# Token routing of a mixture-of-experts tail moved per batch into the attention loop, with the last batch routed from raw tokens

### Which function is being tuned?

```python
x = x + self_attention(layernorm(x))            # 4 batches x 256 tokens, width 256
x = x + latent_cross_attention(layernorm(x), ctx)   # 16 heads, 1601 keys of width 64 per batch
# ffn on h = layernorm(x), 1024 tokens
scores = softmax(h @ gate_w.T)                  # 16 experts
topk_w, topk_idx = top_k(scores, 2)             # weights not renormalised
y = sum over the two chosen e of topk_w * (silu(h @ w_gate[e]) * (h @ w_up[e])) @ w_down[e]   # inner width 176
y = y + (silu(h @ shared_gate) * (h @ shared_up)) @ shared_down                               # inner width 352
x = x + y
```

### What does the change do?

- Batches 0 to 2 are each normalised in the loop (one stretch on VectorE at step 7 of groups 5, 9 and 13) and then routed in small steps spread over 14 steps of the loop: transposes, logits, top two, weights, row numbers. Their scatters are issued in the loop too, those of batch 2 right after its last step.
- So that rows can be placed before the counts are known, every expert gets its own region of 1024 rows in the sorted buffer; a running count per expert (`seen`) starts at the region's base. The first row of each expert tile is computed at the end and read into registers, by TensorE (expert) and by the DMA queue's engine (row).
- The last batch is still routed after the loop. Its logits come from tokens that are not normalised, with gate weights from which the mean over the width is taken off; the scale of the normalisation enters in the exponent only.
- `max` and `max_index` of VectorE find the top two, in place of two rounds of maximum, compare and rank.
- The last group's row sums are added up by TensorE in PSUM (`add_up_last`) from three parts, without the two last additions on VectorE.
- Of the eight shared tiles, five stay ahead of the experts and three follow them; then come the additions of the gathered rows.

```diff
@@ -281,8 +313,24 @@
         s_fin = sem("s_fin")
         s_out = sem("s_out")
 
-        LN3_AT = (13, 7)
         PROJECT_AT = 8
+        LOGITS_AT = [KT * g + 8 for g in (2 * UNITS - 1, 3 * UNITS - 1, G - 2)]
+        TURN, LOGITS, TOP_0, TOP_1, SHIFT, ONEHOT, PICK_SUM, EXPS, WEIGHTS, RANK, HITS, SLOTS, SEEN = (
+            -3, 0, 1, 2, 5, 6, 7, 7, 8, 10, 11, 12, 13)
+        CENTER = 3 * UNITS + 1, 5
+        SCATTER_AT = {2: 0, 6: 1, 10: 2, KT: 3}
+
+        def norms(g, kt):
+            return g >= UNITS and g % UNITS == 1 and kt == 7
+
+        def routes(g, kt, step):
+            return KT * g + kt - step in LOGITS_AT
+
+        def routed(g, kt, step):
+            return LOGITS_AT.index(KT * g + kt - step)
+
+        def scatters(g, kt):
+            return g > 2 * UNITS and g % UNITS == 1 and kt in SCATTER_AT
...
+                    load("late", lc, late_c)
+                if 1 <= g <= 8:
+                    for e in (2 * g - 2, 2 * g - 1):
+                        load("blank", sorted_x[e * REGION:(e + 1) * REGION, :], blank[e * REGION:(e + 1) * REGION, :])
+                if g == 8:
+                    load("blank", sorted_x[E * REGION:SORTED, :], blank[E * REGION:SORTED, :])
...
+            sp.wait_ge(s_tab, 1)
+            rows = [sp.value_load(tab[0:1, 1, t:t + 1], min_val=0, max_val=SORTED - P) for t in range(4)]
             sp.wait_ge(s_xsc, 16 * TOPK * TT)
             for t in range(NT):
                 if t >= XR:
                     landed(t - XR)
-                sp.dma_start(xring[:, t % XR, :], sorted_x[t * P:(t + 1) * P, :]).then_inc(ld_xt[t % XR], 16)
+                sp.dma_start(xring[t % XR], sorted_x[bass.ds(rows[t], P), :]).then_inc(ld_xt[t % XR], 16)
+                if t + 4 < NT:
+                    rows.append(sp.value_load(tab[0:1, 1, t + 4:t + 5], min_val=0, max_val=SORTED - P))
...
+            def add_up_last():
+                g, n = G - 1, KT * G - 1
+                pe.wait_ge(s_hit, B - 1)
+                pe.wait_ge(s_addD, ADDS_D * G - 1)
+                for r in range(2):
+                    mm(ps[64 * r:64 * r + 64, 3, :], ones64[:, :], accD[:, g % 2, r * 512:r * 512 + 512], start=True, stop=False)
+                for r in range(2):
+                    mm(ps[64 * r:64 * r + 64, 3, :], ones64[0:LAST, :], probs[0:LAST, n % 4, r * 512:r * 512 + 512],
+                       start=False, stop=False)
+                pe.wait_ge(s_addP, ADDS_P * G)
+                for r in range(2):
+                    last = mm(ps[64 * r:64 * r + 64, 3, :], ones64[:, :], accP[:, r * 512:r * 512 + 512], start=False, stop=True)
+                last.then_inc(s_sum, 1)
+
...
+            def turn_tokens(b, bank):
+
+                pe.wait_ge(s_xn, 5 + b)
+                for k in range(KD):
+                    for t in range(2):
+                        last = nc.tensor.transpose(ps[:, bank, (2 * k + t) * P:(2 * k + t + 1) * P],
+                                                   xs[b][:, 0, t, k * P:(k + 1) * P], ident[:, :])
+                last.then_inc(s_l3, 1)
+
+            def router(b, bank):
+
+                pe.wait_ge(s_x3, b + 1)
+                if b == 0:
+                    arrived(pe, "gate")
+                for t in range(2):
+                    for k in range(KD):
+                        last = mm(ps[:, bank, t * E:(t + 1) * E], x3T[b][:, k, t * P:(t + 1) * P], gate_sb[:, k * E:(k + 1) * E],
+                                  start=k == 0, stop=k == KD - 1)
+                last.then_inc(s_lg, 1)
...
+            def router_raw(bank):
+
+                pe.wait_ge(s_rawT, 1)
+                for t in range(2):
+                    for k in range(KD):
+                        last = mm(ps[:, bank, t * E:(t + 1) * E], xraw[:, k, t * P:(t + 1) * P], gate_c[:, k, :],
+                                  start=k == 0, stop=k == KD - 1)
+                last.then_inc(s_lg, 1)
+
+            def row_numbers(b, bank):
+
+                pe.wait_ge(s_pick, b + 1)
+                o = ps[:, bank, 0:2 * E]
+                mm(o, before_m, picked[b], start=True, stop=False)
+                mm(o[:, 0:E], ones_m, seen[:, :], start=False, stop=False)
+                mm(o[:, E:2 * E], ones_m, seen[:, :], start=False, stop=False)
+                last = mm(o[:, E:2 * E], ones_m, picked[b][:, 0, :], start=False, stop=True)
+                if b == B - 1:
+                    for n, a in enumerate((seen[:, :], picked[b][:, 0, :], picked[b][:, 1, :])):
+                        last = mm(ps[0:1, bank, 4 * E:5 * E], ones_m[:, 0:1], a, start=n == 0, stop=n == 2)
+                last.then_inc(s_rows, 1)
+
...
+                    if routes(g, kt, TURN):
+                        pe.wait_ge(s_rec, g)
+                        turn_tokens(routed(g, kt, TURN), 3)
+                    if routes(g, kt, LOGITS):
+                        router(routed(g, kt, LOGITS), 3)
+                    if routes(g, kt, RANK):
+                        pe.wait_ge(s_rec, g)
+                        row_numbers(routed(g, kt, RANK), 3)
+                    if (g, kt) == CENTER:
+                        pe.wait_ge(s_rec, g)
+                        gate_sums(3)
...
+            add_up_last()
             shared_up(0)
-            pe.wait_ge(s_exp, 2 * KT * G)
-            project_context(B - 1, 0)
-            shared_up(1)
+            shared_half(1, 0)
+            project_context(B - 1, 3)
+            shared_half(1, 1)
+            turn_raw(3)
             shared_turn(0)
-            shared_up(2)
+            router_raw(3)
+            shared_half(2, 0)
             shared_turn(1)
+            row_numbers(B - 1, 3)
+            shared_half(2, 1)
             shared_down(0)
-            transpose_tokens(1)
+            shared_down(1)
             shared_up(3)
             shared_turn(2)
-            shared_down(1)
-            router(1)
-            shared_up(4)
+            pe.wait_ge(s_cnt, 1)
+            pe.wait_ge(s_hit, B)
+            turn_tokens(B - 1, 3)
+            shared_half(4, 0)
             shared_turn(3)
+            shared_half(4, 1)
             shared_down(2)
-            shared_up(5)
+            shared_down(3)
             shared_turn(4)
...
             for t in range(NT + 2):
                 if t < NT:
                     expert_up(t)
+                if 4 <= t + 4 < NT:
+                    experts.append(pe.value_load(tab[0:1, 0, t + 4:t + 5], min_val=0, max_val=E - 1))
                 if 1 <= t < NT + 1:
                     turn_hidden(t - 1)
                 if t >= 2:
                     expert_down(t - 2)
                 if t + 2 < NT:
                     turn_rows(t + 2)
+            shared_up(5)
+            shared_up(6)
+            shared_turn(5)
+            shared_half(7, 0)
+            shared_down(5)
+            shared_turn(6)
+            shared_half(7, 1)
+            shared_down(6)
+            shared_turn(7)
+            shared_down(7)
 
...
+            def router_exp(b):
+                act.wait_ge(s_neg, b + 1)
+                for t in range(2):
+                    by = lnw[:, 4, t:t + 1] if b == B - 1 else 1.0
+                    acts(all_exp[b][:, t, :], logit[b][:, t, :], ACT.Exp, bias=shift_by[b][:, t:t + 1], scale=by,
+                         accum_out=exp_sum[b][:, t:t + 1])
+                    last = acts(top_exp[b][:, t, :], top[b][:, t, 0:TOPK], ACT.Exp, bias=shift_by[b][:, t:t + 1], scale=by)
+                last.then_inc(s_rexp, 1)
+
             for g in range(G):
                 for kt in range(KT):
...
             read_context(G - 1)
-            tokens_turned(0)
             estimate(G - 1)
+            nc.scalar.preload_act_table_set("silu_and_others")
             shared_silu(0)
-            ln_estimate(5)
             shared_silu(1)
+            nc.scalar.preload_act_table_set("natural_log_exp_and_others")
+            raw_turned(3)
+            ln_estimate(4 + B - 1)
             shared_turned(0)
+            shared_turned(1)
+            router_exp(B - 1)
+            nc.scalar.preload_act_table_set("silu_and_others")
             shared_silu(2)
-            shared_turned(1)
-            tokens_turned(1)
             shared_silu(3)
             shared_turned(2)
-            act.wait_ge(s_rsub, 1)
-            acts(rt[:, 1, :, :], rt[:, 0, :, :], ACT.Exp).then_inc(s_rexp, 1)
-            for t in range(4, TT):
-                shared_silu(t)
-                shared_turned(t - 1)
-            shared_turned(TT - 1)
+            tokens_turned(B - 1, 3)
...
+            def scatter(b, i):
+                c, t = divmod(i, 2)
+                if b == 0 and i == 0:
+                    pool.wait_ge(loads["blank"], 16 * (E + 1))
+                pool.wait_ge(s_xs, b + 1)
+                pool.wait_ge(s_slot, b + 1)
+                nc.gpsimd.indirect_dma_start(sorted_x, bass.IndirectOffsetOnAxis(ap=slot[:, b, c, t:t + 1], axis=0),
+                                             xs[b][:, c, t, :], None).then_inc(s_xsc, 16)
 
```

(221 more changed lines are left out.)

305 lines of the change are left out of this document (131 added, 174 removed).

### Where does the old version spend its time?

The page is one execution under the profiler, slowest core; times in us unless marked ns, Lnnn a source line. Parts: engine busy times, 40 slices in busy tenths (PEclk is TensorE's granted clock), DMA queues, the critical chain, the costliest instruction groups (busy, mean ns, idle before and its releaser), DMA issues.

```text
span 873.3 us, 10196 instructions
## 1 busy us (share of the span) xinstructions
PE 798.6 (91%) x3588; PEld 440.0 (50%) x3588; DVE 493.7 (57%) x698; ACT 385.2 (44%) x753; POOL 428.6 (49%) x218
## 2 busy tenths in 40 slices
PE   5999897999999999999999999999799998649992
PEld 3688443444445444444544444454344366527771
DVE  4247764766765677676567767646775244202223
ACT  2334434555452556545255554525354544114441
POOL 5100039657548474664767557555566810433331
PEclk9999998999999999999999999999899999969996
DMA  9420370000000000000000000000000060143315
GB/s 297 117 98 1 139 295 0 1 1 1 1 20 1 1 1 1 1 0 20 1 30 1 1 1 1 1 1 1 0 1 1 0 265 1 52 137 104 104 50 174
DMA packets 14626, 41.95 MB, mean 48 GB/s; under 512 B 2384, under 2 KB 8912, under 8 KB 14256
## 3 DMA queue, kind: packets, MB, share of 16 engines
q1 hardware_dynamic: 12320, 35.12, 11.9%
q0 software_dynamic: 2256, 6.18, 1.9%
HBM read 34.00 MB, written 11.32 MB: 52 GB/s over the span
## 4 chain that ended last, share of the span: by engine, by line
PE 82%; DVE 5%; ACT 4%; POOL 3%; issue 3%; DMA 2%; SPq 0%; ACTq 0%; POOLq 0%; DVEq 0%
PE ps L433 21%; PE ps L418 14%; PE ps L421 10%; PE ps L463 8%; PE ps L783 4%; PE ps L449 3%; PE ps L601 3%; PE ps L804 3%; ACT big L850 2%; DVE mxp L1182 2%; PE ps L509 2%; POOL sorted_x L1118 2%; PE ps L477 2%; PE ps L680 1%; POOL big L1070 1%
## 5 line engine op out<-in xcount | busy, mean ns | idle before, releaser
L850 ACT ACTIVATE big<-ps 128x512 f32<-128x512 f32 (+1 forms) x416 | 225.5, 593 | 260.0 <-PE ps L421 248.8
L1182 DVE TENSOR_REDUCE mxp<-ps 128x1 f32<-128x804 f32 x256 | 246.1, 991 | 100.4 <-PE ps L465 100.2
L1070 POOL TENSOR_TENSOR big<-big 128x1024 f32<-128x1024 f32 x96 | 252.0, 2625 | 76.3 <-ACT big L850 70.5
L433 PE MATMUL ps<-big,kvn 128*64 128x512 f32 (+1 forms) x832 | 203.0, 606 | 0.0
L418 PE MATMUL ps<-arr 128*128 128x512 f32 (+1 forms) x416 | 187.8, 451 | 12.1 <-ACT big L850 12.1
L421 PE MATMUL ps<-arr 128*128 128x512 f32 (+1 forms) x416 | 166.0, 399 | 0.2 <-DMA arr<-mrow 0.2
L1066 POOL TENSOR_TENSOR big<-big 128x1024 f32<-128x1024 f32 x16 | 38.1, 2384 | 208.3 <-ACT big L850 208.3
L418 PEld LDWEIGHTS ps<-arr 128*128 128x128 f32 (+1 forms) x416 | 77.0, 185 | 88.1 <-ACT big L850 48.0
L463 PE MATMUL ps<-arr 64*128 64x402 f32 x256 | 96.2, 421 | 10.8 <-DVE mxp L1182 9.0
L463 PEld LDWEIGHTS ps<-arr 64*128 64x128 f32 x256 | 42.2, 186 | 116.3 <-issue 78.0
L433 PEld LDWEIGHTS ps<-big,kvn 128*64 128x64 f32 (+1 forms) x832 | 49.8, 136 | 95.4 <-issue 78.9
(11 more groups left out here) (161 smaller groups left out, 809.2 us busy)
## 6 DMA issues: line engine op xcount, KB each, us to landing
wgu_sb<-in_wgu SPq DMA_DIRECT2D x1, 5632.0 KB, 16.7
big<-in_wdn SPq DMA_DIRECT2D x1, 4096.0 KB, 12.7
sorted_x<-in_blank SPq DMA_DIRECT2D x1, 3999.0 KB, 25.0
big<-sorted_x SPq DMA_DIRECT2D x31, 129.0 KB, 2.3
big<-in_wq SPq DMA_DIRECT2D x4, 512.0 KB, 18.2
big<-in_wo SPq DMA_DIRECT2D x4, 512.0 KB, 5.3
big<-placed_y SPq DMA_DIRECT2D x8, 256.0 KB, 4.7
kraw<-in_ctxk SPq DMA_DIRECT2D x4, 416.0 KB, 6.3
```

Source lines behind the costliest of these rows:

```text
L433: last = mm(ps[64 * r:64 * r + 64, 2, :], kvn[0:m, (g // UNITS) % 2, kt, :], probs[0:m, n % 4, r * 512:r * 512 + 512], start=kt == 0, stop ...
L850: acts(probs[0:m, n % 4, half * 512:half * 512 + 512], ps[0:m, half, :], ACT.Exp).then_inc(s_exp, 1)
L1070: nc.gpsimd.tensor_tensor(accP, accP, probs[:, n % 4, :], ALU.add).then_inc(s_addP, 1)
L1182: V.reduce_max(mxp[:, t, half:half + 1], ps[:, 4 + 2 * half:6 + 2 * half, 0:CW], AX.XY).then_inc(s_mrd, 1)
```

### What were the times without the change?

| | |
|---|---|
| median of 3 runs | 875.26 us (875.01 to 883.25) |
| the profiled execution | 875.13 us, span 873.3 us |
| mean granted TensorE clock | 0.968 of full speed |
| busy: PE, VectorE, ScalarE, GpSimd | 91%, 57%, 44%, 49% |
| chain that ended last, by engine | PE 82%, VectorE 5%, ScalarE 4%, GpSimd 3%, issue 3%, DMA 2% |

### What was predicted before the run?

TensorE was taken to bound the loop, and TensorE first, then the scatters, the stretch before the experts. Terms: 36 - 2 - 10 = 24 us gain, giving 851 us, range 841 to 864.

### What happened to the run time?

The edit saved 2.9% of the run time.

| | before | changed |
|---|---|---|
| median | 879.15 us (875.01 to 883.25, 4 runs, three of them those shown above) | 851.03 us (849.30 to 853.32, 4 runs) |
| ratio to before | 1 | 0.9713, 95% interval 0.9669 to 0.9757 |
| profiled execution, its span | 875.13 us, 873.3 us | 851.67 us, 849.9 us |

The change makes the kernel 2.9% faster. The spans of the two profiled executions differ by 23.5 us, and the trace says where. A stretch is measured from start to start: the loop runs from its first exponentials to its last ones (ScalarE, line 850 before, 964 after), the gap from there to the first expert tile on TensorE, and so on.

A forecast was written before the change was run, and what follows sets the result against it.

The forecast's parts named there:

- The stretch between the loop and the experts: From loop's end to first expert tile: four scatters and five shared tiles left, experts start near 741, 36 us earlier.
- The three shared tiles behind the experts: After the expert tiles: 12 us of TensorE, but it has almost nothing to do there, so they cost 1 to 2 us.
- The row sum on TensorE: Last group's row sums: gains nothing, since its third part waits for GpSimd.
- The step that failed: In the loop: three batches' routing and normalisation make it some 10 us longer.
- TensorE's own work: In the loop: three batches add about 2.6 us of TensorE each, 8 us.
- VectorE's small steps: In the loop: small VectorE steps cost perhaps 3 us more.
- The three normalisations: In the loop: half-size, each holds TensorE 2 us, about cancelling today's one of four token tiles at 5.31 us.
- Registers loaded between the expert tiles: Between expert tiles, in the case for a slower kernel: register reads cost 0.4 us each, 12 us in its sum.
- the prediction's case for a slower kernel: VectorE steps, normalisations and register reads add about 72 us, less 5 and 34, ending near 908 us; slower: chance 0.03.

### Why the prediction came out right, and which step of it did not

The forecast was 851.0 us (841 to 864), and 851.03 us were measured. The main cause is as forecast: the stretch between the loop and the expert tiles fell from 79.8 to 40.8 us, because 12 of the 16 scatters and three of the eight shared tiles left it, while the loop grew by 12.6 us and the end by 1.9.

- The stretch between the loop and the experts, forecast 36 us shorter, became 39.0 us shorter. With all 16 scatters put back behind the last batch's routing the stretch grew by 10.0 us, and the expert tiles behind the pause by 2.4 us. With all eight shared tiles put back ahead of the experts it grew by 12.8 us. The prediction named both and was right that TensorE would be the one to set the start: the last scatter had been issued at 743.6 us, and TensorE came to the experts at 752.7.
- The routing of the last batch from raw tokens, which the prediction gave no time of its own, is worth 6.1 us of that stretch: with the last batch normalised first the stretch was 46.9 us. TensorE then stood idle 2.1 us longer, and the rest came of half the clock (0.50) that it was granted behind that. If the three prices simply add up, which no run shows, 10 of the 39 us remain; fewer tokens are routed there, and in the kernel before TensorE also idled through the scatters (busy for 3.52 of the 20 us from 760 to 780).
- The three shared tiles behind the experts, forecast at 1 to 2 us, cost 1.9 us over before. (The prediction dates the last weighing 855.37 us; that is the one ahead of it, and the last starts at 856.24 us.) Put back ahead of the experts, they shortened the last stretch by 2.9 us, against the 12.8 us that they cost there.
- The row sum on TensorE, forecast to gain nothing, gained nothing: 5.7 us from the last exponentials to the logarithm of the sum with either way. The reason forecast, that its third part waits for GpSimd, was wrong: GpSimd was done at 714.98 us, and TensorE reached the third part at 717.72 us, busy until then with the context products and the first two parts.
- The step that failed is the loop, forecast about 10 us longer. It grew by 12.6 us, which looks close, but that is luck: two errors hide in it. The routing costs 19.5 us there, twice the forecast (18.0 to 21.3 in the three kernels that were run with this same loop); and 6.9 us came back from a part of the change that the prediction did not look at. That part is the blank fill of the sorted buffer, which moved from the loop's first group to later ones. Before, the 4 MB fill was issued just ahead of the second batch's context rows, which then took 26.5 us to land; GpSimd waited 11.05 us for them, ScalarE 6.07 us for GpSimd, and TensorE 4.4 us for ScalarE. With the fill alone moved in the kernel before, the rows landed after 13.9 us, the first group took 34.6 in place of 41.5 us, and the kernel 0.992 of its time. The Trainium skill's page "DMA: Bandwidth & Descriptors", section "Queues, rings and completion order", says that each DMA engine takes up descriptors in the order of its ring. The landing times agree: the fill was issued at 101.78 us and landed 25.0 us later, the rows were issued at 102.43 us and landed behind it.
- Within the loop, the terms were mis-sized. TensorE's own work was put at 2.6 us a batch, a figure that no run shows; transposes and logits lengthened their groups by 1.0 to 1.6 us, 4.0 in all, and the row numbers theirs by 0.3 where no maxima run beside them (group 15). VectorE's small steps were put at 3 us; the groups with row numbers and weights beside maxima (8 and 12) became 6.6 us longer. The three normalisations were to cancel the one that they replace, by half the work each. They added 8.4 us: the one of group 13 was as long with two tiles as with four before (42.2 and 42.1 us), and those of groups 5 and 9 added 3.9 and 4.4 us. These sums and 0.5 us in other groups make up the 19.5.
- A normalisation costs more than half of the one before for two reasons. The first is that VectorE's additions and scalings of SBUF tiles stand still while GpSimd adds, and the price is the rest of GpSimd's addition however small they are. Two scalings of 128x256 took 2.78 us beside one of GpSimd's additions and 0.73 us after the loop; the four before the change took 3.40 us, one collision too. Taking the normalisation apart into single steps did not help: its three groups together became 1.2 us longer, and operations on 128x2 numbers took 2.33 and 2.27 us in place of 0.16. With the scaling on ScalarE the loop was 9.1 us shorter and the kernel took 844.86 us. VectorE's own time in those two scalings, 0.73 us, would have given back 2 us in three normalisations; the three groups gave back 7.3 us, so it is the collision that costs. Of these, 5.3 came from group 13, which took 40.4 to 42.2 us in the kernels with its old form, so 3.6 at least.
- The second reason is ScalarE, which waits in order for VectorE's variance before it goes on with the exponentials: 9.0 us in the three normalisations, 2.5 us in the one before the change. Groups 5 and 9 kept 3.0 and 3.4 us with the scaling on ScalarE, and their step 7, in which it waits, was 2.5 and 2.6 us longer than before. With ScalarE's part moved one step on, that step of group 5 took 1.70 us as before the change. A kernel with both remedies was not run, and what the transposes, logits and row numbers cost was not settled piece by piece.
- The row numbers show the same collision without a run of their own. In group 8, VectorE's timeline and then GpSimd's and TensorE's, in the changed kernel:

```profile
416.08 2.29 DVE L1368 SCALAR_TENSOR_TENSOR big<-big 128x512 f32<-128x512 f32 x1
...
418.30 2.79 DVE L1334 TENSOR_REDUCE mxp<-ps 128x1 f32<-128x804 f32 x3
```

```profile
415.45 2.38 POOL L1213 TENSOR_TENSOR big<-big 128x1024 f32<-128x1024 f32 x1
```

```profile
419.33 0.44 PE L518 MATMUL ps<-arr 64*128 64x402 f32 x1 [1.77 <-DVE mxp L1334]
```

An operation that takes 0.69 us after the loop and 0.8 to 1.1 us in the loop's other groups, group 12 apart, takes 2.29 here, in the time of GpSimd's addition; two small operations of the router had just gone ahead of it. The step in question (step 5) is 2.9 us longer than before in groups 8 and 12; that this alone makes it so was not tried.

### What carries over to other kernels?

Work that is taken off the critical stretch pays there by what ends last in it: here scatters and shared tiles each had to go, and either put back cost 10 to 12 us. Work that is added to a full loop is not to be priced by the lengths of its instructions: look at which engine runs beside each new one, and read the same instruction's length in a quiet place for comparison. And a total that agrees with its forecast proves none of the terms; here a loss of 19.5 us and a gain of 6.9 that nobody had looked for made up a term of 12.6 forecast at 10.

### What was not expected of the hardware?

A VectorE operation that reads and writes SBUF can wait inside itself for GpSimd: the trace shows it as one long busy instruction, not as idle time. The operations on 128x2 numbers took 2.33 us when they fell into an addition of GpSimd, 0.16 us otherwise. The batch statistics (0.74 us beside GpSimd, 0.75 after the loop) and the maxima that read PSUM (0.99 us in the mean, beside an addition of GpSimd or alone) were not touched by it. The Trainium skill's page "SBUF — State Buffer", section "Who interferes with whom", states this as a lock: a VectorE instruction with two SBUF inputs, or one in a two-port mode, shares a pair of ports with GpSimd, and whichever comes second stands still for the other's whole instruction. The traces here agree, for `tensor_tensor` with two SBUF inputs (2.33 us) and for `tensor_scalar` (2.27 us).

Registers loaded between the expert tiles, which the prediction's case for a slower kernel had at 0.4 us each, a figure that no run shows, cost nothing that shows. With them 31 tiles took 77.2 us at full clock, and 78.8 us in two kernels whose mean granted clock over the tiles was 0.98; without them they took 78.7 us in the kernel before, at 0.98 too. What does stand in the chain is 1.35 us of issue between the last shared tile and the first expert tile (751.39 us), where the program has TensorE load its first four registers; what it is made of was not tried.
